# Group 0's maxima of two attentions moved into the projections ahead of them

**Profiler page.** How to read it: one execution, slowest core, us unless ns; L and a number is a source line. 1 busy time by engine, 2 the same in 40 slices (tenths; PEclk the granted TensorE clock), 3 DMA queues, 4 the chain that set the end, 5 groups by cost and what they waited for, 6 DMA issues and landing times. The chain is left out here.

```text
span 1855.8 us, 35252 instructions
## 1 busy us (share of the span) xinstructions
PE 1722.4 (93%) x14412; PEld 898.8 (48%) x14412; DVE 1366.4 (74%) x2495; ACT 983.7 (53%) x1167; POOL 123.5 (7%) x220
## 2 busy tenths in 40 slices
PE   6996999999999999999799998899999999999697
PEld 3553433333333333333247676545555555554476
DVE  3774899999999999997365542367878787875485
ACT  2432277777777777778411111026666666667210
POOL 2323000000000000000000000100000000002000
PEclk9998899999999999999899998969999999999798
DMA  6767604433333333331434137833635353532221
GB/s 205 225 183 218 96 9 86 66 62 69 53 54 53 56 54 53 54 57 40 140 92 120 55 108 216 168 54 66 104 69 93 68 94 67 92 70 66 87 81 68
DMA packets 117209, 170.45 MB, mean 92 GB/s; under 512 B 21000, under 2 KB 58264, under 8 KB 116760
## 3 DMA queue, kind: packets, MB, share of 16 engines
q1 hardware_dynamic: 115224, 162.89, 39.4%
q0 software_dynamic: 1824, 5.31, 1.6%
HBM read 103.13 MB, written 64.73 MB: 90 GB/s over the span
## 5 line engine op out<-in xcount | busy, mean ns | idle before, releaser
L515 DVE TENSOR_REDUCE a_mxp<-a_ps_m 128x1 f32<-128x512 f32 x1024 | 634.2, 683 | 44.4 <-PE a_ps_m L383 40.8
L498 ACT ACTIVATE a_p<-a_ps_s 128x1024 f32<-128x1024 f32 x512 | 522.3, 1025 | 166.5 <-PE a_ps_s L423 157.9
L515 DVE TENSOR_REDUCE b_mxp<-b_ps_m 128x1 f32<-128x512 f32 (+3 forms) x768 | 382.0, 550 | 111.7 <-PE b_ps_m L383 104.4
L498 ACT ACTIVATE b_p<-b_ps_s 128x1024 f32<-128x1024 f32 (+3 forms) x384 | 308.6, 811 | 220.7 <-PE b_ps_s L423 217.6
L383 PE MATMUL a_ps_m<-a_slot_qk 62*128 62x512 f32 x640 | 239.2, 451 | 0.8
L423 PE MATMUL a_ps_s<-a_slot_qk 64*128 64x512 f32 x640 | 233.4, 445 | 1.7 <-DMA a_slot_qk<-a_cturned 0.4
L442 PE MATMUL a_ps_o<-a_p,a_slot_v 128*32 128x256 f32 x2560 | 205.6, 390 | 10.0 <-ACT a_p L498 5.4
L423 PEld LDWEIGHTS a_ps_s<-a_slot_qk 64*128 64x128 f32 x640 | 96.3, 185 | 129.3 <-issue 122.7
L383 PE MATMUL a_ps_m<-slot_qk 62*128 62x512 f32 x384 | 143.5, 463 | 0.4
L423 PE MATMUL a_ps_s<-slot_qk 64*128 64x512 f32 x384 | 137.2, 458 | 3.9 <-DMA slot_qk<-a_cturned 3.3
L442 PE MATMUL a_ps_o<-a_p,slot_memory 128*32 128x256 f32 x1536 | 124.4, 394 | 7.3 <-ACT a_p L498 3.3
(11 more groups left out here) (166 smaller groups left out, 2431.3 us busy)
## 6 DMA issues: line engine op xcount, KB each, us to landing
va_groups<-w_o SPq DMA_DIRECT2D x16, 512.0 KB, 3.7
ka_parts<-pa_parts SPq DMA_DIRECT2D x16, 512.0 KB, 3.8
qa_parts<-pa_parts SPq DMA_DIRECT2D x32, 256.0 KB, 3.6
kb_parts<-slot_memory SPq DMA_DIRECT2D x16, 512.0 KB, 3.8
qb_parts<-slot_memory SPq DMA_DIRECT2D x32, 256.0 KB, 3.4
vb_groups<-w_proj SPq DMA_DIRECT2D x16, 512.0 KB, 3.2
a_slot_qk<-qa_parts SPq DMA_DIRECT2D x60, 128.0 KB, 4.8
a_slot_qk<-ka_parts SPq DMA_DIRECT2D x48, 128.0 KB, 6.8
```

The costliest lines, as they stand in the source:

```text
L498: act.activation(p_sb[:, (2 * u + pair) % NP, :, off:CHUNK], ps_s[:, 2 * pair:2 * pair + 2, off:CHUNK], ACT.Exp, scale=scale).then_inc(exp ...
L515: dve.tensor_reduce(to, from_, AX.X, ALU.max).then_inc(piece_taken, 1)
```

**Timings so far.**

- median of 2 runs: 1848.45 us (1839.08 to 1857.81)
- the profiled execution: 1857.57 us, span 1855.8 us
- busy: PE, DVE, ACT, POOL: 93%, 74%, 53%, 7% of the span
- mean DMA rate: 92 GB/s

**Task.**

```python
x = x + attn_a(LN(x))   # q from Wq, k and v from a latent of 64; rotary; full softmax
x = x + ffn(LN(x))      # a 512x512 matrix plus 8 weighted low-rank updates, bias
x = x + attn_b(LN(x))   # q, k, v from w_attn with bias; causal softmax with ALiBi
x = x + ffn(LN(x))
```

**Modification.** The piece functions of `attention` are split off, so that a projection can call them too. 24 pieces of "a" are issued in `project_a`'s last chunk, all 48 pieces of group 0 of "b" in the last chunk of "mid" (with the turning of its first half and the storing of those shift rows). The pieces keep their three banks over both blocks, so the tasks of the last chunk have five banks and not eight. In "b" `AHEAD` is 48, and the preamble is gone; in "a" it has 20 pieces. The first four `keep_clock` matmuls are gone in both. The mask tile of "b" is loaded in two parts. Some buffers are shared or dropped (`zeros`, `rz_sb`).

```diff
-    AHEAD = PPU * (13 if causal else 11)
+    AHEAD = PPU * (12 if causal else 11)
...
+        def pieces_from(lo, hi):
+            if lo == 0:
+                first.wait_loaded(pe)
+                if causal:
+                    pe.wait_ge(masks_loaded, 16)
+            for i in range(lo, hi, PAIR):
+                ahead(0, 0, i, i + PAIR)
...
-            for _ in range(4):
-                keep_clock(CHUNK)
-            for i in range(0, AHEAD, PAIR):
...
+                for i in range(early.pieces, AHEAD, PAIR):
...
+    def wait_left(self, pe):
+
+        for b in range(BANKS - EARLY_BANKS, BANKS):
+            pe.wait_ge(self.drained[b], self.uses[b])
...
@@ project_a, TensorE (cuts: six shares of 4 pieces)
+                def maxima(n):
+                    if c == NC - 1:
+                        early_maxima(cuts[n], cuts[n + 1])
+
+                if c == NC - 1:
+                    banks.wait_left(pe)
+                maxima(0)
                 query(2)
+                maxima(1)
                 rotated(KC)
                 rotated(KC + 1)
+                maxima(2)
                 query(3)
+                maxima(3)
                 rotated(KC + 2)
                 rotated(KC + 3)
+                maxima(4)
+                maxima(5)
@@ project_a, VectorE
+                    if c == NC - 1 and i == KC:
+                        early_maxima(cuts[0], cuts[2])
+                    if c == NC - 1 and i in (KC + 1, KC + 2):
+                        early_maxima(cuts[i - KC + 1], cuts[i - KC + 2])
                     rope(c, i)
...
                 low(c * PT + PT - 1)
+            early_maxima(cuts[4], cuts[6])
@@ output_and_ffn, TensorE (cuts: twelve shares of 4 pieces)
                     for m in range(PT):
+                        if c == NC - 1:
+                            early_maxima(cuts[m], cuts[m + 1])
                         task = ("qk", c, m)
@@ output_and_ffn, VectorE
                     for i in range(PT):
+                        if c == NC - 1:
+                            early_maxima(cuts[i], cuts[i + 1])
                         low(c, i)
                     for t in range(TPC):
+                        if c == NC - 1:
+                            early_maxima(cuts[PT + t], cuts[PT + t + 1])
                         value(c, t)
@@ build
+        early_a = Early(nc, ctx, "a", False, consts, first, ps_m, 24)
+        early_b = Early(nc, ctx, "b", True, consts, first_b, ps_m, 48)
```

More of the change, by code:

```diff
@@ L142, in wait_loaded, with __init__, attention_plan @@
         e.wait_ge(self.all_loaded, 16 * (PAIR * (len(Q_PARTS) + len(K_PARTS)) + 1 + own_rows))
-def attention(nc, tag, causal, scale, consts, q_d, k_d, v_d, o_d, z_d, alibi_d, ones_d, zeros_d, first, more, output, late, to_split):
+class Early:
+    def __init__(self, nc, ctx, tag, causal, consts, first, ps_m, pieces_early):
+        self.pieces = pieces_early
+        attention_plan(self, nc, ctx, tag, causal, consts, first, ps_m)
+def attention_plan(early, nc, ctx, tag, causal, consts, first, ps_m):
     units = [(qh, kt) for qh in range(2) for kt in range((4 * (qh + 1)) if causal else 8)]
@@ L554, in bank_plan, with sb, sem @@
-def bank_plan(tasks):
-    return {task: (n % BANKS, n // BANKS) for n, task in enumerate(tasks)}
+    def sb(name, shape, dt):
+        return ctx.enter_context(nc.sbuf_tensor(f"{tag}_{name}", shape, dt))
+    def sem(name):
+        return ctx.enter_context(nc.semaphore(f"{tag}_{name}"))
+    slots = [first]
+    mxp = sb("mxp", [P, 2, ROWS_H, 2], F32)
+    negm = sb("negm", [P, ROWS_H], F32)
+    cparts = sb("cparts", [P, PAIR, SHIFT_ROWS, ROWS_H // PAIR], F32R)
+    cturned = sb("cturned", [TURNED, P], F32)
@@ new lines, in attention_plan @@
+    if causal:
+        masks = sb("masks", [P, 2 * P + ROW_TILE], BF16)
+        mask_of_query = masks[:, 0:2 * P].rearrange("p (a n) -> p a n", a=2)
+        half_ident = masks[:, 2 * P:]
+        masks_loaded = sem("masks_loaded")
+    rows_set = sem("rows_set")
+    qk_loaded = [sem(f"qk_loaded{j}") for j in range(SLOTS)]
+    first_loaded = [sem(f"first_loaded{j}") for j in range(1, SLOTS)]
+    piece_ready = sem("piece_ready")
+    piece_taken = sem("piece_taken")
+    filled = sem("filled")
@@ new lines, in attention_plan, with pool_maxima, split, parts_of_maxima @@
+    negated = sem("negated")
+    high_ready = sem("high_ready")
+    parts_ready = sem("parts_ready")
+    shift_loaded = sem("shift_loaded")
+    def pool_maxima(pool):
+        def split(columns):
+            return columns.rearrange("p (e n) -> p e n", e=PAIR)
+        def parts_of_maxima(g, qh):
+            pool.wait_ge(negated, g * 2 + (qh + 1))
+            if (g, qh) != (0, 0):
+                before = turned_item(g, 0) if qh else turned_item(g - 1, 1)
+                pool.wait_ge(piece_taken, before + 1)
+            pool.tensor_copy(cparts[:, :, 0, :], split(negm[:, :])).then_inc(high_ready, 1)
+            pool.wait_ge(high_ready, g * 2 + (qh + 1))
+            pool.tensor_tensor(cparts[:, :, 1, :], split(negm[:, :]), cparts[:, :, 0, :].bitcast(F32),
+                               ALU.subtract).then_inc(parts_ready, 1)
+        return parts_of_maxima
@@ new lines, in sync_maxima, with shift_rows @@
+    def sync_maxima(sp):
+        def shift_rows(g, j, qh):
+            sp.wait_ge(piece_taken, turned_item(g, qh) + 1)
+            for tile in range(PAIR):
+                row, n = ROW_TILE * tile + crow, TURNED // PAIR
+                sp.dma_start(slots[j].q[row:row + SHIFT_ROWS, qh, :, :].rearrange("w n t -> w (n t)").rearrange(
+                                 "w (n t) -> w n t", t=P).bitcast(F32),
+                             cturned[tile * n:(tile + 1) * n, :]).then_inc(shift_loaded, 16)
+        return shift_rows
@@ new lines, in loads, with mask_adder, add_mask, tensor_maxima @@
+    def loads(g):
+        return g // SLOTS + (1 if g % SLOTS else 0)
+    def mask_adder(pe):
+        def add_mask(to, mask, row):
+            tile = slice(row, row + ROW_TILE)
+            for half in range(2):
+                pe.matmul(to[:, half * ROW_TILE:(half + 1) * ROW_TILE], mask[tile, half, :], half_ident[tile, :],
+                          start=(half == 0), stop=False, skip_group_check=True)
+        return add_mask
+    def tensor_maxima(pe):
+        add_mask = mask_adder(pe)
+        def maxima(g, j, i):
+            pair, e, qt, half, keys = pieces[i]
+            if i == 0:
+                if j:
+                    pe.wait_ge(rows_set, SETS)
+                    pe.wait_ge(first_loaded[j - 1], K_LOAD)
+                wait_past(pe, qk_loaded[j], loads(g) * LOAD - (K_LOAD if j else 0))
+            wait_past(pe, piece_taken, item(g, i) + (1 - MXB))
+            row = ROW_TILE * e
+            q = slots[j].q[row:row + crow, qt // 4, pair, qt % 4 * P:(qt % 4 + 1) * P]
+            k = slots[j].k[row:row + crow, pair, half * CHUNK:half * CHUNK + keys]
+            diagonal = causal and half == qt // 4
+            if diagonal:
+                add_mask(ps_m[:, bank_of(g, i), keys - P:keys], mask_of_query, row)
+            pe.matmul(ps_m[:, bank_of(g, i), 0:keys], q, k, start=not diagonal, stop=True,
+                      skip_group_check=diagonal).then_inc(piece_ready, 1)
+        def turn_maxima(g, qh):
+            pe.wait_ge(parts_ready, g * 2 + (qh + 1))
+            pe.wait_ge(piece_taken, turned_item(g, qh) + (1 - MXB))
+            pe.matmul(ps_m[0:TURNED, turned_bank(g, qh), 0:P],
+                      cparts[:, :, :, :].rearrange("p e w n -> p (e w n)").bitcast(F32),
+                      consts["ident"][:, :], start=True, stop=True).then_inc(piece_ready, 1)
+        def ahead(s, j, lo, hi):
+            for x in range(lo, hi):
+                past, i = divmod(x, NPC)
+                g, slot = s + past, (j + past) % SLOTS
+                if g < NG:
+                    maxima(g, slot, i)
+                if i == PPU - 1 and 0 < g <= NG:
+                    turn_maxima(g - 1, 1)
+                if i == NPH + PPU - 1 and g < NG:
+                    turn_maxima(g, 0)
+        return ahead
@@ new lines, in vector_maxima, with reduce_piece, negated_maxima, copy_turned @@
+    def vector_maxima(dve):
+        def reduce_piece(g, i):
+            pair, e, qt, half, keys = pieces[i]
+            at = e * (ROWS_H // PAIR) + pair * 4 + qt % 4
+            to, from_ = mxp[:, qt // 4, at, half:half + 1], ps_m[:, bank_of(g, i), 0:keys]
+            dve.wait_ge(piece_ready, item(g, i) + 1)
+            dve.tensor_reduce(to, from_, AX.X, ALU.max).then_inc(piece_taken, 1)
+        def negated_maxima(g, qh):
+            dve.wait_ge(piece_taken, item(g, (NPH, NPC)[qh] - 1) + 1)
+            wait_past(dve, parts_ready, g * 2 + qh)
+            dve.tensor_reduce(negm[:, :], mxp[:, qh, :, :], AX.X, ALU.max, negate=True).then_inc(negated, 1)
+        def copy_turned(g, qh):
+            dve.wait_ge(piece_ready, turned_item(g, qh) + 1)
```

(258 more changed lines are left out.)

362 lines of the change are left out of this document (50 added, 312 removed).

**After the run.** The edit cost 2.7% of the run time.

The changed kernel takes 1902.4 us (median of 11 runs, 1895.4 to 1911.1), the kernel before 1852.5 us (10 runs): a ratio of 1.0271, 95% interval 1.0241 to 1.0302. The profiled execution took 1902.29 us. That of the kernel before took 1857.57 us, 5 us above its median, so the two traces differ by less than the medians do (44.7 us and 49.9 us).

The account below looks back on a forecast made before the run. The prediction took waits between TensorE and VectorE and full load queues to set the time: 1848 + 10 (first attention) + 9 (second), given as about 1866 us, 8 in 10 between 1842 and 1888; within 2%: 0.82.

Parts of the forecast that it names:

- the wait itself: Middle projection's last chunk: TensorE's fourth piece needs VectorE's first maximum, which stands behind the low part of the task before.
- 2.4 us on a task: Middle projection's last chunk: time added on each of eight tasks, with 1.5 us on the rest.
- about +25 us: Middle projection's last chunk: total added by four pieces ahead of each of the 12 tasks.
- about +11: First projection: us added by 24 pieces of 0.68 us (16 us), VectorE being already busy 9.91 of 11 us.
- net +10: First projection and first attention together, in us: step 0 still waits for shift rows behind the loads, gaining almost nothing.
- a third behind the last stores: First projection: the share of the pieces' 16 us on VectorE expected to hide.
- the preambles are set by their loads: Both attentions' preambles (36 and 41 us): DMA queues 0.92 and 0.91 full, loads starting at the same block start.
- The wait for the next group's loads: Start of the second attention: scores start at once, then the next group's pieces wait some 18 us.
- The strongest way to the other side: Small transfers pass the loads, TensorE at full clock through waits: both preambles shrink 20 us more, kernel about 1826 us.
- 16 us back: Second attention: gain from its removed preamble, leaving net +9 us with the middle projection.
- the low clock of the first steps: Second attention's first steps run at clock 0.50 anyway; left as it is, no change counted.
- 1848 + 10 + 9: Whole kernel, in us: 1848 plus net +10 (first attention) and net +9 (second), given as about 1866.

**Why the prediction was right in its direction and short in its size.**

**The main cause.** The kernel took 1902.4 us where 1866 was forecast, because the second attention's 48 pieces in the last chunk of the middle projection cost 40.0 us and not 25: the chunk went from 35.0 to 75.0 us. With these pieces back in the preamble, and the five banks and all else as changed, the kernel took 1864.3 us, with them 1902.4. TensorE takes its work in order, and each fourth piece needs a bank that VectorE empties only after the low part of the task before, which ScalarE has to allow first. Two pieces a task instead of four, which hardly wait (0.5 us in all), cost 8 us; the maximum put ahead of the low part brought 17 us back (1885.4 us).

**Right: the wait itself.** The prediction had TensorE's fourth piece wait behind VectorE's low part and put 2.4 us on a task. The 2.4 us was the time from the end of a task to the start of the next, and the trace has 2.2 to 2.8 us there on the query and key tasks (3.5 us where the turned maxima stand). In it are waits of 1.25 to 1.58 us; with those of the values they make 14.3 us. At full clock the period is 5.2 us (1166.73 to 1171.93) where 5.1 (2.72 + 2.4) was forecast.

**Wrong: "about +25 us" for that chunk.** The sum added the new time between the tasks and left the tasks' own time as it was before, at the full clock (144 matmuls without a gap, clock 1.00 from 1150 on). With a wait ahead of each task the mean granted clock of the chunk was 0.83, seven of twelve tasks ran partly at 1.2 GHz in place of 2.4 and lasted 4.3 to 4.6 us in place of 3.0, and the tasks' matmuls took 46.5 us in place of 35.1. That is 11.4 of the 15 us missing. The other 3.6 us are in the time between the tasks: waits and pieces' matmuls make 28.6 us there, where 25 was put. A filling matmul in each wait of the query and key tasks brought all tasks but the first, which follows an idle time of 8 us that the kernel before has too, to 3.0 us, the chunk to 67 us and the kernel to 1894.3 us. The Trainium skill's page "TensorE: Matmul & The Clock Gate", section "A second HAM failure mode: psum-queue depth-cycling", says that small idle times between groups of matmuls can make the clock go to and fro between its two levels; the trace agrees, with tasks of 3.02 and 4.62 us next to each other.

**Somewhat short: "about +11" and "net +10" for the first attention.** The step was that VectorE is full there, so that 16 us of maxima lengthen the projection but for a third behind the last stores. That third did hide: the last 8 of the 24 maxima run beside the stores, and the other 16 cost VectorE 9.9 us. What was left out is new idle time of VectorE between them, waiting for TensorE's pieces and tasks and for ScalarE: 5.6 us where it was 0.9. So the projection became 13.9 us longer. With the 24 pieces back in the preamble, and the five banks kept, the attention's block began at 180.0 us in place of 193.8. Its preamble returned next to nothing, as forecast: the first exponential came 39.5 us after the block's start, and 40.2 with the 24 pieces put back. In the kernel before it was 36.9. With the pieces put back TensorE waited 5.9 us for the shift rows and 3.3 in the kernel before, which is most of the difference; why they land later is not shown.

**Half right: the preambles are set by their loads.** That a shorter preamble would still wait until the load queues are empty was the prediction's reading, and it holds. The second attention's scores did start at once, at 1239.8 us, but a few matmuls later the next group's first piece stood in TensorE's order and waited for its loads. From the block's first load to the first exponential of "b" it took 41.4 us in the kernel before, 36.5 without a preamble, and 35.2 with 24 pieces in it. The wait for the next group's loads was put at 18 us; it was 32.3, since slot 1's q (a slot is the buffer of a group) landed only as the queues ran empty. With slot 2's loads moved behind the start of step 0 this wait was 18.8 us, the first attention's wait for its shift rows 0.2 in place of 18.9, and the kernel 1871.0 us, though the projections were as long as in the changed kernel. The Trainium skill's page "DMA: Bandwidth & Descriptors", section "Issuing engines are not separate DMA queues", says that transfers issued from SyncE and GpSimd run on the same DMA engines and interleave; the trace agrees: GpSimd's k for slot 2, issued from 1242.3 us on, landed 16.1 us later (median), ahead of SyncE's q for slot 1, issued from 1242.0 to 1244.7, which TensorE awaited until 1273. The strongest way to the other side, small transfers that pass the loads, did not come.

**Wrong: "16 us back" in the second attention.** By the traces 11.7 us came back, and only 4.9 of them from the preamble. The prediction left the low clock of the first steps as it was; the other 6.8 came there, and they fit the clock, though no run separates it: before, TensorE stood at 0.50 from its first scores to about 1258 us, 33 us after the first exponential; after, to about 1289, 15 us after it.

The sum by the traces is 13.8 + 40.0 - 11.7 + 2.6 = 44.7 us (the 2.6 were not followed up), where the prediction had 11 - 1 + 25 - 16 = 19 (its 1848 + 10 + 9 is 1867, not 1866). Of the 26 us between the two sums 15 are in the middle chunk, 4 in the first projection with its attention, 4 in the second attention and 3 in the rest.

**What to carry to other kernels.**

Work moved into an engine's gaps is paid for by the order in both queues: count how many pieces the banks take without an answer from the other engine, put no more than that ahead of each task (here two pieces hardly waited and four did; three were not tried), and put the answer ahead of what can wait. When TensorE is to wait where it ran through, reckon its own work partly at half clock as well. Before a preamble is shortened, look at what its end waits for: here it was the bytes in the load queues, and moving the loads that are not needed yet was worth 31 us in the changed kernel, nearly as much as taking the second attention's pieces out (38). No run moves these loads in the kernel before, or joins the remedies, so whether early pieces can pay at all stays open.

**Not expected.**

The clock stays low under steady work for very different times. At the start of "b", with TensorE busy throughout, the granted clock by stretches of 5 us was in the kernel before

```profile
1245.00:1250.00 5.00, 5.00 (x32) 2.23 (x30) 3.38 (x6) 2.05 (x2) 0.00 (x0) 0.50 0.08 17
1250.00:1255.00 5.00, 5.00 (x34) 2.31 (x32) 2.09 (x5) 2.05 (x2) 0.00 (x0) 0.50 0.00 0
1255.00:1260.00 5.00, 5.00 (x49) 2.17 (x47) 3.48 (x7) 2.05 (x2) 0.00 (x0) 0.69 0.00 0
```

and in the changed kernel, with its first exponential at 1274.25,

```profile
1283.00:1288.00 5.00, 5.00 (x48) 3.03 (x46) 1.11 (x3) 1.37 (x4) 0.00 (x0) 0.50 0.00 0
1288.00:1293.00 5.00, 4.68 (x46) 2.66 (x48) 4.65 (x11) 3.54 (x5) 0.41 (x2) 0.91 0.07 16
```

From the first copy of sums to the second it took 25.6 us before, 19.4 after, 23.7 with only the first attention's pieces put back and 19.6 with only the second's. No run here tells what makes the difference; it moves such a comparison by some 6 us. The first projection varies too: in the six traces with the first attention's pieces early and the first projection the same, that attention's block began between 190.7 and 195.1 us, 10.9 to 15.3 after the kernel before. The forecast of 11 lies within this, and the 13.8 us of the sum is one execution's.
